# Second half's normalisation, four logits and the third attention's weight parts around the first experts' head

### Which function is being tuned?

```python
t = t + _L2_attn_ref(_ln_t(t), ...)          # "attention 2"
t = t + _L2_ffn_ref(_ln_t(t), ...)           # "the first experts"
t = t + _L3_attn_ref(_ln_t(t), ...)          # "the third attention": Wq3, Wk3, Wv3, Wo3, bo3
t = t + _L3_ffn_ref(_ln_t(t), ...)

def _L2_ffn_ref(x, gate_w, gate_b, w1, b1, w2, b2):   # 2048 rows of 128, 8 experts, TOP_K = 2
    gate_logits = flat_x @ gate_w + gate_b
    raw_weights = softmax(gate_logits)
    top_w, top_idx = top_k(raw_weights, 2)
    gate_output = (one_hot(top_idx) * top_w[..., None]).sum(axis=-2)
    h = gelu(einsum('td,edh->teh', flat_x, w1) + b1)
    expert_out = einsum('teh,ehd->ted', h, w2) + b2
    return einsum('ted,te->td', expert_out, gate_output)

def _ln_t(v):
    return (v - mean(v)) / sqrt(var(v) + 1e-5)
```

### What was edited?

The second half's layer norm in the head is divided: DVE applies it to rows 0 to 3 as before, and ACT to rows 4 to 7 as x * rstd - mean * rstd. POOL takes the power in two halves of four and then the shift for ACT; DVE makes the negated mean in the block in front. PE's transposes and the store of the rows wait for both. Four of the first half's eight logits move to the end of PE's work in attention 2's block. The high parts of the third attention's weights (ACT) and their subtractions (POOL) move into attention 2's block, with the temporary in a part of `bb2`; the parts of its bias `bo3` move to the start of POOL's work in the first block. `oh` is released together with `ej`.

```diff
@@ tiles @@
+        nmean, shift = sb("nmean", [P, S, B]), sb("shift", [P, S, B])
@@ first block, POOL @@
+            chp.done(pool.tensor_copy(bo3p[:, 0], wc("bo3", rows=3)))
+            chp.wait()
+            chp.done(pool.tensor_tensor(bo3r[:], wc("bo3", rows=3), bo3p[:, 0], ALU.subtract))
+            chp.wait()
+            chp.done(pool.tensor_copy(bo3p[:, 1], bo3r[:]))
+            chp.wait()
+            chp.done(pool.tensor_tensor(bo3p[:, 2], bo3r[:], bo3p[:, 1], ALU.subtract))
+            chp.wait()
+            for i in range(3):
+                chp.done(pool.tensor_scalar(bo3p[:, i], bo3p[:, i], wc("ident", i, i + 1, rows=3), None, ALU.mult))
+            chp.wait()
+            chp.done(pool.tensor_tensor(bo3s[:], bo3p[:, 0], bo3p[:, 1], ALU.add))
+            chp.wait()
+            chp.done(pool.tensor_tensor(bo3s[:], bo3s[:], bo3p[:, 2], ALU.add))
+            chp.wait()
@@ ahead of attention 2's block @@
-        gs = {n: sem("gate_" + n) for n in "ltp lt".split()}
+        w3 = {n: sem("w3_" + n) for n in "h l r o".split()}
+        wtmp = bb2[:, B - 1, P:2 * P]
+        gs = {n: sem("gate_" + n) for n in "ltp lt nrm".split()}
@@ attention 2, POOL @@
+            for i, (name, wh, wl) in enumerate((("Wq3", wq3H, wq3L), ("Wk3", wk3H, wk3L), ("Wv3", wv3H, wv3L))):
+                pool.wait_ge(w3["h"], i + 1)
+                pool.tensor_tensor(wl[:], wc(name), wh[:].bitcast(F32), ALU.subtract).then_inc(w3["l"], 1)
+            pool.wait_ge(w3["h"], 4)
+            pool.wait_ge(m2["q"], 2)
+            pool.tensor_tensor(wtmp, wc("Wo3"), wo3[:, 0], ALU.subtract).then_inc(w3["r"], 1)
@@ attention 2, ACT @@
+            for name, wh in (("Wq3", wq3H[:]), ("Wk3", wk3H[:]), ("Wv3", wv3H[:]), ("Wo3", wo3[:, 0])):
+                act.activation(wh, wc(name), ACT.Copy).then_inc(w3["h"], 1)
@@ attention 2, PE @@
+            pe.wait_ge(gs["lt"], 1)
+            for b in range(4):
+                pe.matmul(ps[:, 6, b * E:(b + 1) * E], lnT[:, 0, b * P:(b + 1) * P], wc("gate2"), start=True, stop=True)
@@ attention 2, DVE @@
-            ln_variance(dve, chv, 1)
-        w3 = {n: sem("w3_" + n) for n in "h l r o".split()}
+            chv.wait()
+            dve.tensor_scalar(nmean[:, 1, 4:], mv[:, 1, 4:, 0], -1.0, None, ALU.mult)
+            dve.tensor_scalar(var[:, 1, :], mv[:, 1, :, 1], LN_EPS, None, ALU.add).then_inc(ln["var"], 1)
@@ semaphores @@
-                     act=NT, hm=0, ht=NT, hH=NT, hL=NT, yp=NT, yo=NT, fin=0, ftp=0, fo=0, fst=0, oh=0)
+                     act=NT, hm=0, ht=NT, hH=NT, hL=NT, yp=NT, yo=NT, fin=0, ftp=0, fo=0, fst=0)
@@ experts(): tiles @@
-            wtmp = own("wtmp", [P, P]) if layer == 0 else None
@@ experts(), SP @@
+                        if s == 1:
+                            sp.wait_ge(gs["nrm"], 1)
@@ experts(), POOL @@
-                    ln_pool(pool, nn, 1)
+                    pool.wait_ge(ln["var"], S * nn + 2)
+                    for half in (slice(0, 4), slice(4, 8)):
+                        pool.tensor_tensor(rstd[:, 1, half], var[:, 1, half], halfs[:, half], ALU.pow).then_inc(ln["rst"], 1)
+                    pool.wait_ge(ln["rst"], S * nn + 3)
+                    pool.tensor_tensor(shift[:, 1, 4:], nmean[:, 1, 4:], rstd[:, 1, 4:], ALU.mult).then_inc(ln["rst"], 1)
...
-                    for i, (name, wh, wl) in enumerate((("Wq3", wq3H, wq3L), ("Wk3", wk3H, wk3L), ("Wv3", wv3H, wv3L))):
-                        pool.wait_ge(w3["h"], i + 1)
-                        pool.tensor_tensor(wl[:], wc(name), wh[:].bitcast(F32), ALU.subtract).then_inc(w3["l"], 1)
-                    pool.wait_ge(w3["h"], 4)
-                    pool.tensor_tensor(wtmp[:], wc("Wo3"), wo3[:, 0], ALU.subtract).then_inc(w3["r"], 1)
...
-                    pool.tensor_tensor(wo3[:, 2], wtmp[:], wo3[:, 1], ALU.subtract).then_inc(w3["o"], 1)
-                    chp.done(pool.tensor_copy(bo3p[:, 0], wc("bo3", rows=3)))
-                    chp.wait()
-                    chp.done(pool.tensor_tensor(bo3r[:], wc("bo3", rows=3), bo3p[:, 0], ALU.subtract))
-                    chp.wait()
-                    chp.done(pool.tensor_copy(bo3p[:, 1], bo3r[:]))
-                    chp.wait()
-                    chp.done(pool.tensor_tensor(bo3p[:, 2], bo3r[:], bo3p[:, 1], ALU.subtract))
-                    chp.wait()
-                    for i in range(3):
-                        chp.done(pool.tensor_scalar(bo3p[:, i], bo3p[:, i], wc("ident", i, i + 1, rows=3), None, ALU.mult))
-                    chp.wait()
-                    chp.done(pool.tensor_tensor(bo3s[:], bo3p[:, 0], bo3p[:, 1], ALU.add))
-                    chp.wait()
-                    chp.done(pool.tensor_tensor(bo3s[:], bo3s[:], bo3p[:, 2], ALU.add))
-                    chp.wait()
+                    pool.tensor_tensor(wo3[:, 2], wtmp, wo3[:, 1], ALU.subtract).then_inc(w3["o"], 1)
@@ experts(), ACT @@
-                    for name, wh in (("Wq3", wq3H[:]), ("Wk3", wk3H[:]), ("Wv3", wv3H[:]), ("Wo3", wo3[:, 0])):
-                        act.activation(wh, wc(name), ACT.Copy).then_inc(w3["h"], 1)
+                    act.wait_ge(ln["rst"], S * nn + 4)
+                    for b in range(4, B):
+                        k = act.activation(xc[:, 1, b, :], t[:, 1, b, :], ACT.Identity, scale=rstd[:, 1, b:b + 1], bias=shift[:, 1, b:b + 1])
+                    k.then_inc(gs["nrm"], 1)
@@ experts(), ACT, after the second exponential @@
-                    act.activation(wo3[:, 1], wtmp[:], ACT.Copy).then_inc(w3["h"], 1)
+                    act.activation(wo3[:, 1], wtmp, ACT.Copy).then_inc(w3["h"], 1)
@@ experts(), PE @@
-                    for s in range(S):
-                        for b in range(B):
-                            if s == 0:
-                                pe.wait_ge(gs["lt"], 1)
-                            elif b % 4 == 0:
-                                pe.wait_ge(z["lt"], z0["lt"] + 1 + b // 4)
-                            x = logits(row(0, s, b), lnT[:, s, b * P:(b + 1) * P])
-                        x.then_inc(z["lgp"], 1)
-                        if s == 0:
-                            ln_transposes(pe, nn, gs["ltp"], 1, 0, 4)
+                    for b in range(4, B):
+                        x = logits(row(0, 0, b), lnT[:, 0, b * P:(b + 1) * P])
+                    x.then_inc(z["lgp"], 1)
+                    for g, there in ((0, ln["nrm"]), (1, gs["nrm"])):
+                        pe.wait_ge(there, S * nn + 2 if g == 0 else 1)
+                        for b in range(4 * g, 4 * g + 4):
+                            x = pe.transpose(ps[:, 2 + g, (b % 4) * P:(b % 4 + 1) * P], xc[:, 1, b, :], ident)
+                        x.then_inc(gs["ltp"], 1)
+                    for b in range(B):
+                        if b % 4 == 0:
+                            pe.wait_ge(z["lt"], z0["lt"] + 1 + b // 4)
+                        x = logits(row(0, 1, b), lnT[:, 1, b * P:(b + 1) * P])
+                    x.then_inc(z["lgp"], 1)
@@ experts(), PE, ahead of the tiles @@
-                    pe.wait_ge(z["oh"], z0["oh"] + 1)
@@ experts(), DVE, tables() @@
-                    dve.tensor_copy(ej[:], ejf[:]).then_inc(z["tab"], 1)
+                    x = dve.tensor_copy(ej[:], ejf[:])
...
-                        dve.tensor_scalar(oh[:], ejf[:], wc("expert"), None, ALU.is_equal).then_inc(z["oh"], 1)
+                        x = dve.tensor_scalar(oh[:], ejf[:], wc("expert"), None, ALU.is_equal)
+                    x.then_inc(z["tab"], 1)
@@ experts(), DVE @@
-                    ln_apply(dve, nn, 1)
+                    dve.wait_ge(ln["rst"], S * nn + 2)
+                    for b in range(4):
+                        k = dve.tensor_scalar(xc[:, 1, b, :], t[:, 1, b, :], mv[:, 1, b, 0:1], rstd[:, 1, b:b + 1], ALU.subtract, ALU.mult)
+                    k.then_inc(ln["nrm"], 1)
```

### Where does the old version spend its time?

The page is one execution under the profiler, slowest core; times in us unless marked ns, Lnnn a source line. Parts: engine busy times, 40 slices in busy tenths (PEclk is TensorE's granted clock), DMA queues, the critical chain, the costliest instruction groups (busy, mean ns, idle before and its releaser), DMA issues. The chain is left out here.

```text
span 621.9 us, 10346 instructions
## 1 busy us (share of the span) xinstructions
PE 503.7 (81%) x3062; PEld 395.8 (64%) x3062; DVE 433.9 (70%) x1235; ACT 284.4 (46%) x754; POOL 286.1 (46%) x269
## 2 busy tenths in 40 slices
PE   9998995889667999999148899999857668777752
PEld 4785563859534999998147787777647346555531
DVE  2628559998876458544388799999997866555534
ACT  4523134400311764444236899999861023333324
POOL 1093438879344677775112111111112157777750
PEclk9698576999658999999665555555555799999995
DMA  6000070000550111212500000000004011112216
GB/s 226 1 1 2 0 271 0 1 1 1 188 150 26 49 52 52 52 53 43 147 1 2 1 2 0 0 0 0 1 2 114 22 35 51 52 52 51 51 48 199
DMA packets 26508, 31.06 MB, mean 50 GB/s; under 512 B 3105, under 2 KB 21538, under 8 KB 26338
## 3 DMA queue, kind: packets, MB, share of 16 engines
q1 hardware_dynamic: 21474, 20.29, 10.1%
q0 software_dynamic: 4992, 10.23, 6.4%
HBM read 20.16 MB, written 10.36 MB: 49 GB/s over the span
## 5 line engine op out<-in xcount | busy, mean ns | idle before, releaser
L1103 POOL DMA_INDIRECT xg<-rows_in,idx x78 | 76.5, 981 | 36.5 <-issue 21.6
L1109 POOL DMA_INDIRECT rows_out<-yo,idy x78 | 77.0, 988 | 31.8 <-issue 18.3
L1161 ACT ACTIVATE hraw<-ps 128x512 f32<-128x512 f32 (+1 forms) x78 | 38.3, 492 | 94.1 <-PE ps L1271 94.1
L1471 DVE TENSOR_TENSOR hidden<-ps,hidden 128x512 fp32r<-128x512 f32 (+1 forms) x78 | 43.3, 555 | 42.5 <-ACT hidden L1168 42.5
L1292 PE MATMUL ps<-wHL,hidden 128*128 x234 | 68.8, 346 | 0.6 <-DVE hidden L1471 0.4
L1295 PE MATMUL ps<-wHL,hidden 128*128 x234 | 53.9, 230 | 0.0
L1627 ACT ACTIVATE p<-s 128x256 bf16<-128x256 bf16 x128 | 51.6, 413 | 3.5 <-DVE s L1823 3.4
L1587 POOL CAST vp<-v3f 128x256 bf16<-128x256 f32 x8 | 3.6, 450 | 95.8 <-ACT s L1618 95.8
L1292 PEld LDWEIGHTS ps<-wHL,hidden 128*128 128x128 f32 x234 | 44.1, 189 | 2.9 <-issue 1.4
L1154 ACT ACTIVATE xa<-ps 128x128 fp32r<-128x128 f32 x78 | 21.9, 281 | 50.2 <-PE ps L1255 49.7
L1295 PEld LDWEIGHTS ps<-wHL,hidden 128*128 128x128 f32 x234 | 44.6, 191 | 0.0
(11 more groups left out here) (287 smaller groups left out, 1398.6 us busy)
## 6 DMA issues: line engine op xcount, KB each, us to landing
wraw<-in_ex SPq DMA_DIRECT2D x2, 2048.0 KB, 10.1
rows_in<-both SPq DMA_DIRECT2D x8, 512.0 KB, 5.9
both<-rows_out SPq DMA_DIRECT2D x16, 256.0 KB, 4.1
wraw<-in_ex SPq DMA_DIRECT2D x1, 3072.0 KB, 12.7
w<-in_pack SPq DMA_DIRECT2D x1, 1582.0 KB, 8.3
xg<-rows_in,idx POOLq DMA_INDIRECT x78, 2.6
rows_out<-yo,idy POOLq DMA_INDIRECT x78, 2.3
xs<-in_x SPq DMA_DIRECT2D x4, 256.0 KB, 4.6
```

The source lines that it names most:

```text
L1103: pool.indirect_dma_start(xg[:, j % NXG, :], None, xs_d[:], bass.IndirectOffsetOnAxis(idx[:, j:j + 1], 0)).then_inc(ld[j % NXG], 16)
L1109: pool.indirect_dma_start(ys_d[:], bass.IndirectOffsetOnAxis(idy[:, j:j + 1], 0), yo[:, j % NYO, :], None).then_inc(st[j % NYO], 16)
L1161: act.activation(hraw[:, j % 2, :], ps[:, HB + j % 2, 0:hid], ACT.Gelu if layer == 0 else ACT.Silu).then_inc(z["act"], 1)
L1471: dve.tensor_tensor(hL[:, j % 2, :], ps[:, HTB + j % 2, 0:hid], hH[:, j % 2, :].bitcast(F32), ALU.subtract).then_inc(z["hL"], 1)
```

### What were the times without the change?

| what | us |
|---|---|
| time, median of 3 (623.58 to 624.12) | 623.7 |
| profiled execution, its own time | 623.73 |
| its span in the profile | 621.9 |
| PE / DVE / ACT / POOL busy over the span | 503.7 / 433.9 / 284.4 / 286.1 |
| head of the first experts: POOL's rstd begins to first gather issued | 162.00 to 193.09 |
| granted PE clock, 155 to 162 / 162 to 167 / 167 to 173 / 173 to 184 / 184 to 200 | 0.85 / 0.50 / 0.50 / 0.51 / 0.89 |
| PE busy from 200 to 240, at a granted clock of 1.00 | 40.00 of 40 |
| ranking of the first half on DVE: sum of the exponentials begins to `maskb` begins plus 0.20 | 168.11 to 171.35 |
| ranking of the second half, the same | 173.68 to 177.66 |
| POOL idle in the first block between `bn_s` and `wb` | 25.36 |
| the four subtractions L1076 and L1078 on POOL | 0.68, 0.63, 0.41, 0.40 |
| last operation of attention 2's block, DVE `var` | 161.52, for 0.17 |

### What did the forecast say?

The head was taken as one chain with nothing overlapping DVE's ranking, the expert loop behind as bound by PE. Terms -2.2 - 0.6 + 0.4 + 0.15 = -2.25 gave 621.5 us, range 620.1 to 622.9.

### What happened to the run time?

New time over old: 0.9968, so close to no change.

| | before | after |
|---|---|---|
| time, median of 9 (lowest to highest) | 623.9 us (623.36 to 627.64) | 621.95 us (620.72 to 623.51) |
| ratio, 95% interval | | 0.9968 (0.9954 to 0.9982) |
| profiled execution, its own time / its span | 623.73 / 621.9 us | 622.78 / 621.0 us |
| PE / DVE / ACT / POOL busy | 503.7 / 433.9 / 284.4 / 286.1 | 508.6 / 432.3 / 285.4 / 285.9 |

The account below looks back on a forecast made before the run.

Parts of the forecast that it names:

- Normalisation split between DVE and ACT, and the logits: First experts' head: DVE starts earlier and does four rows, ACT the others; early logits leave without gain: 2.2 us saved.
- bo3 away from the ranking: Head, second half's ranking: the bo3 chain on POOL no longer slows DVE's comparisons, 0.6 us saved.
- The four subtractions in the block in front: Attention 2's block: DVE's last three rows meet POOL's four moved subtractions (2.1 us of POOL), 0.4 us paid.
- Small operation and barrier: Barrier before the head: extra small DVE operation and four logits ending about when DVE does, 0.15 us paid.
- The rival, a clock that rises late behind the earlier head: First tiles run at half PE clock, front loses over 0.5 us: about 624.9 us; slower by over 0.2%, chance 0.05.

Follow-up runs that it names:

- second series: The changed kernel run once more, unaltered, on the same chip as the run with bo3 alone, for a second trace: 621.63 us, ratio 0.9977 against the kernel before.

### Why was the prediction right?

The forecast was 2.25 us less than 623.7; measured were 1.95 and, in a second series, 1.75 less by the medians. The main cause of the gain is the shorter head of the first experts, the stretch from POOL's first rstd to the first gather, ahead of the loop over tiles: 27.95 and 28.19 us in two traces of the changed kernel, against 31.09 before. That is 2.9 to 3.1 us, of which 1.1 to 1.9 us are paid back because the block in front, attention 2's, now ends later.

- **Normalisation split between DVE and ACT, and the logits: 2.2 us forecast, 2.25 measured** (from the head's start to DVE's first use of the second half's logits 10.62, then 8.37). The total was right, the path to it less so, and that is in part luck. The forecast let all eight transposes start 2.9 us behind the head's start. The first four started at 2.22 and the last four, which wait for ACT's rows, only at 4.00. With the split alone undone the figure is 9.74: with everything else moved, the split brings 1.37. The other 0.88 is that DVE's eight rows no longer run beside POOL's subtractions: they took 3.46 us before and 2.58 with POOL quiet. Two parts of the change remove this disturbance, and the split alone is enough: with the subtractions put back into the head behind the memsets and the split kept, DVE's four rows ended at 164.24 us, POOL's subtractions began at 165.23, and the figure was 8.37 again. With the four early logits put back it is 8.83, so they are worth 0.46, where the prediction gave them nothing. By the rows they can be worth it only beside the split: with it undone PE was idle for 2.45 us ahead of the transposes, longer than the 1.8 us of four logits.
- **bo3 away from the ranking: 0.6 us forecast, 0.65 measured.** The second ranking took 3.98 us before and 3.33 in both traces of the changed kernel. With this move alone the trace shows the same 3.33; the time, 622.83 against 623.38 us, can't be told from no change.
- **The four subtractions in the block in front: +0.4 us forecast, 0.96 measured. This is the step that missed.** DVE's rows in front ended at 157.68 us before and 158.64 after. Before, POOL ended at 156.57, and the four rows then left ran freely, 0.33 us each. After, each of these four rows shared its time with one of POOL's subtractions and ended about 0.1 us behind it (rows at 157.30, 157.90, 158.27 and 158.64; subtractions at 157.22, 157.81, 158.19 and 158.55), in both traces. The prediction counted three rows and priced the meeting at 0.4. With the subtractions alone put back into the head, the rows ended at 157.7 again, the head started at 162.08 us instead of 163.12 to 163.94, and the kernel took 621.17 us against 623.5 before. That is 2.3 us faster, by the medians more than the full change; the times alone don't tell the two apart. In the head the same subtractions cost nothing once they stand behind the normalisation (27.96 us from start to gather), because POOL and DVE both have slack there.
- **Small operation and barrier, +0.15 us forecast: 0.1 in one trace, 1.0 in the other.** The new `nmean` operation adds 0.08. From the start of DVE's last operation in front to the head's start it was 0.48 us before, and 0.50 and 1.38 after. PE sat idle for 3.5 us before its last transposes, against 0.97 before, for two reasons: DVE's rows come 1.0 us later, and PE's sums ahead of them ended 1.5 to 1.6 us earlier, since the granted clock at 138 to 142 us was 1.00 in both traces and 0.67 before. In the first trace the granted clock fell to 0.50 before the transposes: eight of them took 1.97 us instead of 1.09, and the four early logits, 1.88, ended at 163.66, 0.9 us behind DVE. In the second trace the clock fell only after the transposes. With six filler multiplications in the idle stretch transposes and logits took 1.09 and 1.06 us and the start came 0.48 us after the start of DVE's last operation, but the kernel took 621.6 us, no measurable difference. So this can cost an execution 0.9 us, and the medians show no cost.
- **The rival, a clock that rises late behind the earlier head,** did not come in either trace. The expert loop (first gather to the first read-back) took 107.63 us before and 107.43 and 107.55 after, although the granted clock at 192 to 196 us was 0.75 before and 0.54 and 1.00 in the two traces after.

The terms as measured, second trace: -2.25 - 0.65 - 0.24 + 1.12 (later start) = -2.0 us at the first gather, 193.09 to 191.07. The 0.24 is the rest of the head, where PE's last eight row-number products took 0.47 us instead of 0.70; it is no work of the change, for in the first trace it is nothing. Forecast were -2.8 for the head and +0.55 for the front; measured are -3.14 and +1.12, and in the first trace -2.90 and +1.94. In the second trace, the one nearer to its median, the forecast held in sum because a cost that was 0.57 us too small stood partly against 0.34 us of the head that it did not count. The span of that trace is 2.5 us shorter than before, so 0.5 us lie behind the first gather; where is open.

Beside POOL's operations of 2.36 us, DVE's rows of 0.34 us took up to 2.39 us, and beside the bo3 chain a comparison with both inputs in SBUF took 0.38 us instead of 0.17. The Trainium skill, page "SBUF — State Buffer", section "Who interferes with whom", says that VectorE and GpSimd share one pair of SBUF ports as an exclusive lock: `tensor_scalar` can take it in its two-port modes, `tensor_tensor` with both inputs in SBUF contends with GpSimd's reads, and in a two-port mode the second to come is blocked fully. The traces agree.

After equal idle stretches of 3.50 and 3.48 us, one trace of the changed kernel had the lower clock for its transposes (1.97 us), the other the higher (1.09 us). The Trainium skill, page "TensorE: Matmul & The Clock Gate", Part 1, says that the activity monitor runs free of the kernel, so the same kernel changes clock at different points in different executions. The two traces agree.

### What carries over to other kernels?

Before POOL work is moved out of a busy stretch, look at what DVE does where it goes: beside a row of POOL operations, queued SBUF-to-SBUF work of DVE can be held until the last of them ends (here 0.96 us for four short rows). A better place is one where DVE waits for somebody else (here the head itself, behind the normalisation), and a stretch before a barrier is dear, since every engine pays for it. And when two parts of a change each remove the same disturbance, ask what each is worth without the other: here the split alone kept DVE's rows in the head clear of POOL's subtractions, so moving these to the front as well delayed the head by 1.0 us and shortened nothing.

### What did the runs show of the hardware?

- In one contended stretch the cost moved between neighbours and its sum stayed. In the head's table step, where tables of row numbers are made, with POOL's 128x1248 product beside it, DVE took 0.55 us for `rowno` and 6.70 us for `lanes` before, and 2.66 and 4.62 us after: 7.25 and 7.28 together.
- POOL's power took 1.64 us for 128x8, 1.02 for 128x4, 0.58 for 128x1: by these three a fixed part of about 0.4 us, an estimate. Two halves cost 1.99 us together, but the first is there 0.6 us earlier.
- ACT needs more for a normalised row than DVE: four rows of 128x128 took 1.65 us on ACT (0.48 each, overlapped) and 1.11 us on DVE (0.34 each). ACT's half is the one that PE waited for: its transposes started at 167.94 us, 0.66 after the first four had ended.
